# A macaron layer on eight cores: one layer norm in the place of two, a convolution out of PSUM, a softplus series on GpSimd, and a reordered scan

### What is the reference?

```python
def layernorm(x): return (x - mean(x)) / sqrt(var(x) + 1e-5)
def fp4_linear(x, w): return fp4_blocks(x) @ fp4_blocks(w).T      # blocks of 16, E2M1 grid
def ffn(x): return fp4_linear(silu(fp4_linear(x, w_gate)) * fp4_linear(x, w_up), w_down)
def attn(x):                      # x is (4, 1024, 256)
    x = x + mamba2(layernorm(x) * ln1_w + ln1_b)
    return x + mlp(layernorm(x) * ln2_w + ln2_b)     # 256 -> 1024 (gelu) -> 256
def mamba2(x):                    # D_INNER 512, 8 heads of 64, state 64, 4 taps
    z, xBC, dt_raw = split(x @ in_proj_w.T)
    dt = softplus(dt_raw + dt_bias)
    xBC = silu(sum(conv_w[:, k] * shifted(xBC, k) for k in range(4)) + conv_b)
    xs, Bm, Cm = split(xBC)
    dA = exp(dt * -exp(A_log)); dtx = dt[..., None] * xs
    # scan over the 1024 tokens: h = dA * h + dtx x B;  y = h . C
    y = scan(dA, dtx, Bm, Cm) + D_param * xs
    y = y * silu(z)
    y = y * rsqrt(mean(y * y) + 1e-5) * norm_w
    return y @ out_proj_w.T
x = x + 0.5 * ffn(layernorm(x))
x = x + attn(layernorm(x))
x = x + 0.5 * ffn(layernorm(x))
```

### Which lines change?

The first norm and the norm of the attention layer become one pass: statistics are taken of `X` per tile inside the first FFN, and the second variance is worked out from the first (the root of v(1 + eps) + eps squared). ScalarE centres and scales the tiles. The affine step is written back to PSUM and split from there. The convolution reads the in-projection's PSUM bank and no copy of it; three columns at the border of the groups come from sums on GpSimd. The softplus series and the decay are GpSimd's, 22 dependent steps a group. In the scan the segment sums are fp32r passes of a high and a low part, the low part spread by ScalarE; the scores, the turned B and the decay sums of all four chunks are made once; the skip is scaled by channel on GpSimd and turned by TensorE into the bank where y is summed. The plan is changed with it.

```diff
-        def norm_apply_dve(dve, n, source, tiles, to):
-            dve.wait_ge(rs_ready, n + 1)
-            for t in range(tiles.start, tiles.stop):
-                ins = dve.tensor_scalar(to[:, t, :], source[:, t, :], mv[:, t, 0:1], rstd[:, t:t + 1], ALU.subtract, ALU.mult)
-            return ins
...
+        def stats_dve(dve, t):
+            dve.wait_ge(res_ready, t + 1)
+            dve.bn_stats(stats[:, t, :], X[:, t, :]).then_inc(ln_chain, 1)
+            dve.wait_ge(ln_chain, t + 1)
+            dve.bn_aggr(mv[:, t, :], stats[:, t, :]).then_inc(st_ready, 1)
...
-        def first_norm_dve(dve, b):
-            g, x_group, tiles = batch(b)
...
+            return g, range(a, e), slice(g * GROUP + a, g * GROUP + e)
+        def root_pool(pool, b):
+            _, _, tiles = batch(b)
+            pool.wait_ge(st_ready, tiles.stop)
+            pool.tensor_scalar(ve[:, tiles], mv[:, tiles, 1], 1.0 + EPS, EPS * EPS, ALU.mult, ALU.add).then_inc(ve_done, 1)
+            pool.wait_ge(ve_done, b + 1)
+            pool.tensor_tensor(rstd[:, tiles], ve[:, tiles], neg_half[:, 0:1].to_broadcast([P, tiles.stop - tiles.start]),
+                               ALU.pow).then_inc(rs_ready, 1)
...
+        def centred(t):
+            return m_xn[:, t, :] if t < GROUP else A[:, t - GROUP, :]
+        def normed(b, t):
+            return m_xn[:, t, :] if b == 0 else own_xn[:, t, :]
+        def centre_act(act, t):
+            if t == 0:
+                act.wait_ge(w_turned_ready, 2 * J)
+            act.wait_ge(st_ready, t + 1)
+            act.activation(centred(t), X[:, t, :], ACT.Identity, scale=-1.0, bias=mv[:, t, 0:1]).then_inc(m_centred_ready, 1)
+        def scale_act(act, b):
+            g, in_group, tiles = batch(b)
+            act.wait_ge(rs_ready, b + 1)
+            act.wait_ge(m_centred_ready, tiles.stop)
+            for t in in_group:
+                m = act.activation(normed(b, t), centred(g * GROUP + t), ACT.Copy, scale=rstd[:, g * GROUP + t:g * GROUP + t + 1])
+            m.then_inc(m_xn_ready, 1)
+        def once_act(act, b):
+            act.wait_ge(once_rs_ready, b)
+            for t in batch(b)[1]:
+                m = act.activation(A[:, t, :], A[:, t, :], ACT.Copy, scale=once_rstd[:, t:t + 1])
+            m.then_inc(a_ready, 1)
         def m_turned(b):
-            return ip if b == 0 else (yx, seg[0])
+            return ip[0:2] if b == 0 else (yx, seg[0])
...
         def m_affine_act(act, b):
             if b == 0:
                 act.wait_ge(const_in, 16 * N_CONST)
-            else:
-                act.wait_ge(m_xlo_ready, b * KD)
+                act.activation(minus_ln1[:, :], ln1_wc[:, :], ACT.Copy, scale=-1.0).then_inc(minus_ready, 1)
+                act.wait_ge(minus_ready, 1)
             for kt in range(KD):
                 act.wait_ge(m_xt_ready, b * KD + kt + 1)
-                act.activation(m_xT[:, kt, columns(b)], m_turned(b)[kt][:, columns(b)], ACT.Identity,
-                               scale=ln1_wc[:, kt:kt + 1], bias=ln1_bc[:, kt:kt + 1]).then_inc(m_xa_ready, 1)
+                act.activation(m_turned(b)[kt][:, columns(b)], m_turned(b)[kt][:, columns(b)], ACT.Identity,
+                               scale=minus_ln1[:, kt:kt + 1], bias=ln1_bc[:, kt:kt + 1]).then_inc(m_xa_ready, 1)
...
                    .then_inc(m_xhi_ready, 1)
         def m_split_dve(dve, b):
             g = BATCHES[b][0]
             for kt in range(KD):
                 dve.wait_ge(m_xhi_ready, b * KD + kt + 1)
-                dve.tensor_tensor(m_xT_lo[g][:, kt, columns(b)], m_xT[:, kt, columns(b)],
-                                   m_xT_hi[g][:, kt, columns(b)].bitcast(F32), ALU.subtract).then_inc(m_xlo_ready, 1)
+                dve.tensor_tensor(m_xT_lo[g][:, kt, columns(b)], m_turned(b)[kt][:, columns(b)],
+                                  m_xT_hi[g][:, kt, columns(b)].bitcast(F32), ALU.subtract).then_inc(m_xlo_ready, 1)
+        def used_bank(g, n):
+            return (ip[0], ip[1], ip[2], ip[0], ip[1])[n] if g == PREFIX else (seg[0], ip[0], ip[1], seg[0], ip[0])[n]
         def use_bank(pe, g, n):
-            before = g * CT + n - 1
-            if before > 0:
-                pe.wait_ge(ip_used, before)
+            convolved = ((0, 0, 0, 1, 2), (0, CT - 1, CT, CT + 1, CT + 2))[g][n]
+            if convolved > 0:
+                pe.wait_ge(conv_ready, convolved)
             return used_bank(g, n)
-        def used_bank(g, n):
-            return ip[(g * CT + n) % 2]
...
         def channel_act(act, g, n):
             ct = ORDER[n]
             act.wait_ge(ip_ready, g * CT + n + 1)
-            act.wait_ge(halo_ready, g + 1)
             act.activation(xs[g][:, ct, :], used_bank(g, n), ACT.Identity, bias=cbias[:, ct:ct + 1],
-                           scale=taps[:, ct, TAPS - 1:TAPS])
-            act.activation(raw[:, ct, TAPS - 1:TAPS - 1 + GT], used_bank(g, n), ACT.Copy).then_inc(ip_used, 1)
-        def conv_dve(dve, g, n, between):
-            ct = ORDER[n]
+                           scale=taps[:, ct, TAPS - 1:TAPS]).then_inc(ip_used, 1)
+        def conv_dve(dve, g, n):
+            ct, bank = ORDER[n], used_bank(g, n)
             ch = Chain(dve, conv_chain, g * CT + n, TAPS - 2)
             dve.wait_ge(ip_used, g * CT + n + 1)
-            for k in range(TAPS - 1):
+            if g == PREFIX:
+                dve.tensor_scalar(halo[:, ct, :], bank[:, GT - (TAPS - 1):GT], carry[:, 0:1], None, ALU.mult)\
+                   .then_inc(halo_ready, 1)
+            else:
+                if n == 0:
+                    dve.wait_ge(halo_chain, 4)
+                dve.tensor_tensor(xs_own[:, ct, 0:TAPS - 1], xs_own[:, ct, 0:TAPS - 1], halo_sum[:, ct, :], ALU.add)\
+                   .then_inc(halo_added, 1)
+                dve.wait_ge(halo_added, n + 1)
+            for k in range(TAPS - 2, -1, -1):
+                back = TAPS - 1 - k
+                if back > 1:
+                    ch.last()
+                ins = dve.scalar_tensor_tensor(xs[g][:, ct, back:GT], bank[:, 0:GT - back], taps[:, ct, k:k + 1],
+                                               xs[g][:, ct, back:GT], ALU.mult, ALU.add)
                 if k > 0:
-                    ch.last()
-                ins = dve.scalar_tensor_tensor(xs[g][:, ct, :], raw[:, ct, k:k + GT], taps[:, ct, k:k + 1],
-                                               xs[g][:, ct, :], ALU.mult, ALU.add)
-                if k < TAPS - 2:
                     ch.step(ins)
                 else:
                     ins.then_inc(conv_ready, 1)
-                next(between, None)
-                next(between, None)
             ch.close()
-        def halo_dve(dve):
-            dve.wait_ge(conv_ready, CT)
-            dve.tensor_scalar(raw[:, :, 0:TAPS - 1], raw[:, :, GT:GT + TAPS - 1], carry[:, 0:1], None, ALU.mult)\
-               .then_inc(halo_ready, 1)
+        def halo_sums_pool(pool):
+            pool.wait_ge(halo_ready, CT)
+            pool.wait_ge(const_in, 16 * N_CONST)
+            pool.tensor_tensor(halo_sum[:, :, :], halo[:, :, :], taps[:, :, 0:1].to_broadcast([P, CT, TAPS - 1]), ALU.mult)\
+                .then_inc(halo_chain, 1)
+            pool.tensor_tensor(halo_part[:, :, 0:2], halo[:, :, 1:3], taps[:, :, 1:2].to_broadcast([P, CT, 2]), ALU.mult)
+            pool.tensor_tensor(halo_part[:, :, 2:3], halo[:, :, 2:3], taps[:, :, 2:3], ALU.mult).then_inc(halo_chain, 1)
+            pool.wait_ge(halo_chain, 2)
+            pool.tensor_tensor(halo_sum[:, :, 0:2], halo_sum[:, :, 0:2], halo_part[:, :, 0:2], ALU.add).then_inc(halo_chain, 1)
+            pool.wait_ge(halo_chain, 3)
+            pool.tensor_tensor(halo_sum[:, :, 0:1], halo_sum[:, :, 0:1], halo_part[:, :, 2:3], ALU.add).then_inc(halo_chain, 1)
         def per_head(v):
             return v[:, :].unsqueeze(1).to_broadcast([P, GROUP, NH])
...
             return v.rearrange("p (t h) -> p t h", t=GROUP)
-        DT_STEPS = 1 + 16
         def dt_start_dve(dve, g):
-            ch = Chain(dve, dt_chain, g, DT_STEPS)
             dve.wait_ge(dt_turned, g + 1)
-            if g > 0:
-                dve.wait_ge(du_ready, g)
-            dve.tensor_tensor(by_tile(dp[:, :]), by_tile(sc[:, 0:GROUP * NH]), per_head(dtb), ALU.add).then_inc(dt_used, 1)
-            dve.wait_ge(dt_used, g + 1)
-            ch.done(dve.tensor_scalar(dpos[:, :], dp[:, :], 0.0, None, ALU.max))
-            dve.scalar_tensor_tensor(dneg[:, :], dp[:, :], 0.0, dpos[:, :], ALU.min, ALU.subtract).then_inc(dneg_ready, 1)
+            dve.tensor_tensor(by_tile(dp[:, g, :]), by_tile(dt_bank(g)[:, 0:GROUP * NH]), per_head(dtb), ALU.add)\
+               .then_inc(dt_used, 1)
         def dt_exp_act(act, g):
+            act.wait_ge(dt_used, g + 1)
+            act.activation(dneg[:, g, :], dp[:, g, :], ACT.Abs).then_inc(dneg_ready, 1)
+            act.activation(dpos[:, g, :], dp[:, g, :], ACT.Relu)
             act.wait_ge(dneg_ready, g + 1)
-            if g > 0:
```

(214 more changed lines are left out.)

243 lines of the change are left out of this document (99 added, 144 removed).

### What does the profiler show before the change?

One profiled execution on the slowest core, in us unless ns is written; L12 is line 12 of the kernel. 1 busy time (PEld: TensorE's weight loads), 2 busy tenths in 40 slices (PEclk: granted clock), 3 DMA queues, 4 the chain that ended last, 5 costly groups with the idle time before them and its releaser, 6 DMA issues.

```text
span 291.0 us, 3655 instructions; the slowest of 8 cores (288.1 to 291.0 us)
## 1 busy us (share of the span) xinstructions
PE 225.0 (77%) x1182; PEld 175.6 (60%) x1182; DVE 226.3 (78%) x483; ACT 142.6 (49%) x294; POOL 136.5 (47%) x155
## 2 busy tenths in 40 slices
PE   0038969699999568766796988999878996968785
PEld 0026647578888455642584544765667996656774
DVE  4789999988788988789979968689964476694581
ACT  2235656556655345677139562333453554633442
POOL 2475677568767515326352504565611053332540
PEclk9999998999999979997758897999989997998999
DMA  5997100000000000000000000000000000000001
GB/s 136 297 330 205 21 0 3 1 0 2 0 1 2 0 0 0 0 2 1 1 0 0 18 0 2 0 2 0 0 3 0 1 2 0 1 0 2 0 18 54
DMA packets 8050, 8.07 MB, mean 28 GB/s; under 512 B 2592, under 2 KB 7200, under 8 KB 8032
## 3 DMA queue, kind: packets, MB, share of 16 engines
q1 hardware_dynamic: 7216, 7.06, 8.5%
q10 hardware_dynamic: 816, 0.79, 0.9%
HBM read 7.19 MB, written 0.52 MB: 26 GB/s over the span
## 4 chain that ended last, share of the span: by engine, by line
DVE 43%; PE 23%; POOL 12%; issue 9%; ACT 9%; DMA 2%; SPq 0%; DVEq 0%; POOLq 0%; ACTq 0%
DVE xs_prefix L1146 4%; PE gu L295 4%; PE gu L297 4%; PE gu L296 4%; DVE xs_own L1146 4%; DMA X<-in_L_attn_x 2%; DVE h_room L639 2%; POOL hq L540 2%; DVE h_room L572 2%; POOL hq L543 2%; DVE stats L973 2%; POOL rstd L968 1%; PE hT_ps L302 1%; DVE w L398 1%; POOL m_xT L1316 1%
## 5 line engine op out<-in xcount | busy, mean ns | idle before, releaser
L295 PE MATMUL gu<-gu_hi,f_xT_hi 128*128 128x512 f32 (+1 forms) x72 | 30.8, 428 | 4.4 <-DVE h_room L639 2.6
L296 PE MATMUL gu<-gu_lo,f_xT_hi 128*128 128x512 f32 (+1 forms) x72 | 28.9, 402 | 0.0
L297 PE MATMUL gu<-gu_hi,f_xT_lo 128*128 128x512 f32 (+1 forms) x72 | 28.8, 400 | 0.0
L540 POOL TENSOR_TENSOR hq<-h_magic,h_room 128x704 f32<-128x704 bf16 (+1 forms) x12 | 18.0, 1497 | 22.2 <-DVE h_room L639 22.2
L526 POOL TENSOR_TENSOR xq<-x_magic,f_xn 128x256 f32<-128x256 bf16 x12 | 8.4, 704 | 23.8 <-DVE f_xn L631 23.8
L295 PE MATMUL xd<-dn_hi,hT_hi 128*128 128x256 f32 x60 | 18.6, 310 | 1.3 <-ACT hT_lo L714 0.7
L295 PEld LDWEIGHTS gu<-gu_hi,f_xT_hi 128*128 128x128 f32 x72 | 14.9, 206 | 7.5 <-DVE h_room L639 3.3
L302 PE MATMUL gu<-ident,wq 128*128 128x128 f32 x24 | 5.7, 385 | 16.9 <-POOL wq L413 15.5
L296 PE MATMUL xd<-dn_lo,hT_hi 128*128 128x256 f32 x60 | 17.2, 286 | 0.0
L1146 DVE SCALAR_TENSOR_TENSOR xs_own<-raw,taps,xs_own 128x512 f32<-128x512 f32 x15 | 15.4, 1041 | 2.1 <-ACT raw L1137 1.9
L297 PE MATMUL xd<-dn_hi,hT_lo 128*128 128x256 f32 x60 | 17.1, 285 | 0.0
(11 more groups left out here) (297 smaller groups left out, 800.2 us busy)
## 6 DMA issues: line engine op xcount, KB each, us to landing
in_raw<-in_L_attn_in_proj_w SPq DMA_DIRECT2D x1, 1160.0 KB, 15.1
fc_raw<-in_L_attn_fc_w SPq DMA_DIRECT2D x1, 1024.0 KB, 18.9
pj_raw<-in_L_attn_proj_w SPq DMA_DIRECT2D x1, 1024.0 KB, 20.6
X<-in_L_attn_x ACTq DMA_DIRECT2D x3, 256.0 KB, 14.8
w<-in_L_ffn_w_down SPq DMA_DIRECT2D x2, 352.0 KB, 9.0
out_raw<-in_L_attn_out_proj_w SPq DMA_DIRECT2D x1, 512.0 KB, 16.5
out_x<-X SPq DMA_DIRECT2D x4, 128.0 KB, 1.7
w<-in_L_ffn_w_gate SPq DMA_DIRECT2D x1, 384.0 KB, 4.0
```

The lines of the kernel that those rows point to most:

```text
L295: pe.matmul(out, w_hi, m_hi, start=start, stop=False, skip_group_check=shared)
L296: pe.matmul(out, w_hi, m_lo, start=False, stop=False, skip_group_check=shared)
L297: return pe.matmul(out, w_lo, m_hi, start=False, stop=stop, skip_group_check=shared)
L540: pool.tensor_tensor(hq[:, odd, cols], h_magic[:, odd, cols], h[:, odd, cols], ALU.subtract)\
```

### How fast was the old version?

| | |
|---|---|
| time, median of 3 | 294.71 us (293.46 to 294.92) |
| the profiled execution | 292.75 us, its span on the slowest core 291.0 us |
| busy, share of the span | TensorE 77%, VectorE 78%, ScalarE 49%, GpSimd 47% |
| granted TensorE clock, mean of a core | 0.929 to 0.935 |
| chain that ended last, by engine | VectorE 43%, TensorE 23%, GpSimd 12%, issue 9%, ScalarE 9% |

### What did the forecast say?

VectorE was taken to bound the time at roughly 95 to 205 us of the span. Saving 16 us ahead of the scan and 6 us in it took 294.7 us to 272.7 us, predicted as 273 us, range 262 to 284 us.

### Did it help?

New time over old: 1.0129, so slower.

The kernel after the change took 297.69 us (median of 4, 297.45 to 297.75), against 294.81 us for the kernel before in the same comparison: ratio 1.0129, 95% interval 1.0101 to 1.0157. It is slower by 1.3%, clear of the interval; by a limit of 2% it counts as the same. One execution of the kernel before, 302.01 us, fell into a slower state of the chip, and the ratio goes by the others, so it is not that of the two medians.

A forecast was written before the change was run, and what follows sets the result against it.

The forecast's parts named there:

- VectorE bounds the stage ahead of the scan: From first FFN's end to the scan, VectorE limits; about 21 us leave it, 16 us counted on the path.
- What leaves VectorE: Ahead of the scan: convolution 9 us less, second norm's application 5.2 us, softplus series at least 6.5 us; about 21 us.
- The convolution: Ahead of the scan: thirty VectorE steps, 29.4 us, fall to about 20.4 us at 0.68 us each with one PSUM operand.
- the strongest way to a slower time: Ahead of the scan: GpSimd's series and bank waits serialise the stage, eating 22 us and 4 more: about 299 us; slower 0.06.
- 1.5 us saved for each of four chunks: In the scan: skip addition gone, cheaper segment sums, work done once ahead, less added TensorE and ScalarE work; 6 us.
- The term for the segment sums: In the scan: a chunk's two fp32 sums, 0.75 us each, become two fp32r passes each, guessed at half that.
- the small chances for a time no better than before: For the whole kernel: same 0.03, slower 0.06, against faster 0.91.

### Why was the prediction wrong?

**The main cause.** The kernel got slower, 297.7 us for 294.8, because the plan of the change puts work that nobody yet needs (four ScalarE passes that rescale A, the stream inside the attention layer, and four weight splits for the MLP, ScalarE and GpSimd passes each) between the first preparation of a chunk and the first chunk of the scan. With these two put into a wait of ScalarE ahead of the scan, the small GpSimd roots that the rescaling needs put earlier too, and nothing else changed, the kernel took 287.05 us, 0.977 (0.974 to 0.980) of the time before. By the medians that placement costs 10.6 us (by the two ratios to before, 1.0129 and 0.9771, 3.5%), more than the whole loss. The rest of the change brings 6.8 us net, against 293.85 us for the kernel before in that comparison.

**How it costs so much.** Two things work together in the kernel as it is, and a third shows when only half is moved. First the order: ScalarE works its list in order, and the square and the split of the first chunk's y, ready at 174.4 us, came behind the misplaced work at 179.1 us. Secondly the clock: TensorE was idle for 5.6 us by this, the granted clock of the next 10 us was 0.50, that is 1.2 GHz, and then 0.67; sixteen small matmuls of a chunk took 3.52 us and not 1.90. The step from the first chunk to the second became 15.6 us and the next 13.7 us; with the work elsewhere they were 9.5 and 9.2 us at a granted clock of 1.00. Of these 10.6 us the longer gap is 4.6 us (5.6 for 1.04); that the other 6 us are the lower clock is an estimate. The third is contention: with the rescaling alone moved the kernel took 299.6 us, no less, as GpSimd's four split passes (4.92 us back to back) now ran beside a VectorE product of two SBUF operands, which took 5.87 us for 0.98 us in the kernel as it is. With those GpSimd passes alone put later as well, the product took 0.98 us and the kernel 286.5 us. With the splits alone moved and the rescaling left, it took 293.1 us: the rescaling still left a gap of 3.5 us on TensorE and the clock still fell. Its eight cores had the same gap, and the second step took 9.5 to 9.8 us on the four that were soon back at the full clock and 13.8 to 15.4 us on the others, which tells the part of the clock from that of the gap. So the order of ScalarE's list and the fallen clock explain the kernel as it is, and the contention explains why half of the cure did not help.

The Trainium skill, page SBUF — State Buffer, section Who interferes with whom, says that a VectorE instruction with two SBUF inputs contends with a GpSimd instruction that reads SBUF, and that the one that comes second is fully blocked until the first is done. The trace agrees: in the run that took 299.6 us the VectorE product began 0.6 us into a GpSimd instruction of 1.03 us. It shows more, as the product was not let in before any of the four that followed without a break, and ended 0.56 us after the last.

The Trainium skill, page TensorE: Matmul & The Clock Gate, section "Wait — 56ns, not 53.3ns?", gives 426.7 ns from start to start for 512 columns at 1.2 GHz and 215.7 ns at 2.4 GHz. The chain of the kernel after agrees with the first (0.43 us) and lies a little above the second (0.23 to 0.24 us). In it, matmuls of that width stand one behind another after TensorE's idle time of 5.2 us that ended at 130.7 us, first at the lower and then at the higher level (start, duration, engine, line):

```profile
131.77 0.43 PE hT_ps L306
...
135.48 0.24 PE gu L306
```

**Step: VectorE bounds the stage ahead of the scan, and 16 of its 21 us are saved on the path.** That VectorE was the limit was right: 42.8 of the 61 us of the stage's chain of waits were its work before. What leaves VectorE was right too and even too small: 28.6 us over the kernel. The convolution, forecast at 0.68 us a step and 9 us less, came to 0.75 us a step and 7.1 us less; the 0.68 us were those of a plain product, another instruction. But the step from there to the path failed. The stage, from the residual of FFN tile 6 to the first matmul of the scan, took 57.2 us for 61.0 us: 3.8 us, not 16. The sum put the next limit at nothing. After the change VectorE is 0.8 us of the stage's chain on the slowest core, and TensorE with 31.1 us and ScalarE with 19.6 us fill it. Some of that is new waiting: the last tile's residual stood behind a reciprocal that waited 6.4 us for ScalarE, and was added 4.9 us later than before (means of the cores), though tile 6 was 2.4 us earlier.

The 22 dependent softplus steps on GpSimd, with waits for PSUM banks, were named as the strongest way to a slower time. The steps were not it: in the kernel as it is the sums that need them begin about 5 us after the series has ended, and GpSimd is 2.6 us of the stage's chain. With both moves made and the series begun later, to take the 6.4 us wait away, its 7.35 us came onto the chain, the first chunk began only 1.3 us earlier, and the kernel took 290.1 us, no less than without. That the measured 297.7 us lies near the 299 us of that forecast is luck. How much of the missing 12 us each wait of TensorE and ScalarE holds was not settled.

**Step: 1.5 us saved for each of four chunks.** With the misplaced work gone, the scan, first chunk to last update of A, takes 43.3 us for 42.7 us before: no gain of 6 us at all. The first two steps are shorter, 9.5 us for 10.5 to 13.5 us and 9.2 us for 9.6 us, but the third is 11.7 us for 10.7 us. TensorE is idle for 1.87 us in it, where before it had no gap above 0.9 us between 175 and 212 us; its first matmul after that waits for VectorE's normed tile for the MLP (core 0 with both moves made):

```profile
201.83 0.65 PE L1625 MATMUL gu<-ident,d_xn 128*128 128x128 f32 x4 [1.87 <-DVE d_xn L1614]
```

Behind it the granted clock was between 0.50 and 0.66 from 200 to 210 us on the eight cores, where it had been at 1.00, and the sixteen matmuls of the last chunk took 3.51 us. The kernel as it is has the same gap 10 us later, and the fall on seven of its eight cores. No run takes this gap away, so what it costs is open.

The term for the segment sums was misread. The 0.75 us of the forecast are one of the two instructions that make a half; a half took 1.02 us at the full clock and takes 0.71 to 0.73 us as two fp32r passes, so TensorE is spared 0.6 us a chunk, where 0.75 us were counted. With the sums back in fp32 and ScalarE's spreads gone as well, the kernel took 297.2 us, the same as after (297.7): with the misplaced work in place, the pair brings nothing. What it would bring without that work was not run.

**The mechanism that was absent.** The sum priced what each instruction costs and never walked ScalarE's list across the seam between the stages. The diff showed the rescaling (its `once` stages) and the splits there, between the first preparation and the first chunk, and a sum of busy times has no place for them: 3.9 us of ScalarE passes in a stage where ScalarE is half idle. The range, 262 to 284 us, and the small chances for a time no better than before (0.03 for the same within 2%, 0.06 for slower) rested on that. Even with the misplacement mended, at 286.5 to 287.1 us, the kernel stays above the range, for the two steps above.

### What carries over to other kernels?

When work is put "where an engine has room", look at what stands behind it in that engine's list at that moment, and whether what it delays is what TensorE waits for: a few microseconds there can turn into ten, as TensorE's clock falls with the gap. Put such filler into a wait that the profile shows and that does not end soon, and check both engines of a split job: the GpSimd half can hold up VectorE's SBUF to SBUF work. An engine 98% busy in a stretch says what limits now, not how much is won by relieving it; for that, find what the chain would consist of without it. Count a dependent series by its latency, and look whether something waits for its last step.
